# Causal mask of the second attention block: from a product on TensorE to an addition by VectorE in the score banks

## The chip, the cores and the metric

The kernel runs on one core of a Trainium2 chip. The metric is the device time of one execution in microseconds (us), as the median of several runs; smaller is better.

## The reference

One layer stack over x of shape (1, 1024, 256), float32 throughout: attention a, a quantised feed-forward block, attention b, the same feed-forward block again, each with a layer norm ahead and a residual. The change concerns attention b, a latent attention with 16 heads. What matters of it, for one head:

```
q = concat(q_c, rope(q_r)); k = concat(k_c, rope(k_r))          # 128 + 64 wide
scores = (q @ k.T) / sqrt(192)
scores = where(key > query, -inf, scores)                       # causal
probs = softmax(scores);  attn = probs @ v
```

The kernel folds the key's latent projection into the query, so that a score is a product over 128 rows with one key that all heads share, and the value is the 64-wide latent `c_tok`.

## The kernel before

**Steps and pairs.** The function `attention` (L114 on) is called for attention b with two heads at a time (`hu = 2`). A step is one head and one tile of 128 queries; it needs the scores of the query tile `qt` against the first (qt + 1) * 128 keys. The order of the 128 steps is: pair of heads, query tile 0 to 7, head of the pair. So a pair of heads is 16 steps, 0 to 15, which grow from 128 to 1024 keys, and the whole runs over 8 pairs. Below, steps are counted within a pair.

**A step's work.** TensorE (PE) makes the scores in PSUM, three passes (q_hi k_hi, q_hi k_lo, q_lo k_hi) of up to 512 columns for each bank (L180), and then adds the causal mask to the last 128 columns with a fourth product: identity times a bfloat16 mask of 0 and -1e30, accumulated on the scores (L182). VectorE (DVE) takes the negated row maximum out of PSUM (L229). ScalarE (ACT) takes exp(scores - maximum) into `prob_b`, with the row sum (L255). PE transposes the probabilities in blocks of 128 (L191), up to four blocks into a bank; the even-numbered banks of transposes are copied out by ACT (L247), the odd-numbered by DVE (L232). When both heads of a tile are through, PE multiplies them by `c_tok` (L204), and DVE copies the result (L237).

**Banks and orders.** Scores rotate through four banks; a step of over 512 keys takes two, so its scores wait until the exponential two steps back is done (`before`, a wait on `exp`). Transposes alternate between banks 4 and 5; each waits until the copy two banks back is out (`out_even`, `out_odd`). PE turns the probabilities of step i - 2 after the scores of step i. Each engine runs its instructions in the order in which they are written; in one round DVE's order is: the maximum of step i, the odd copy of the step turned in this round, the copy of the result, then the query work.

**Query work.** `QueriesB` makes the queries of the next pair between the steps. A half query of 512 columns is made by PE (L1657 to L1659, bank 7) in steps 0, 3, 6 and 9 (3, 5, 7 and 9 in the first pair); ACT copies its rotary part (L1676), DVE multiplies by the cosine (L1669), SyncE moves the rotary halves by DMA, and GpSimd (POOL) finishes the rotation (L1713, L1717). After steps 12 and 15, ACT rounds the finished query (`hi`, L1732) and DVE takes the remainder (`lo`, L1740). Ahead of step 0 of the first pair the queries of the first two heads are made in halves (L1687, L1691 and L1705 on DVE). The last pair has no query work beside it.

Of the kernel before, what the change touches and what calls it, by code (L numbers as in the profile page):

```python
# [33 lines left out]
P = 128  # L34
# [71 lines left out]
def attention(nc, ctx, k, name, hu, passes, value, width, lag_short, pool_unit=None, extra=None):  # L106
# [6 lines left out]
    s = Stage(ctx, nc, name)  # L113
    units = [(g, qt) for g in range(NH // hu) for qt in range(NT)]  # L114
    steps = [(u, j) for u in range(len(units)) for j in range(hu)]
    qt_of = [units[u][1] for u, _ in steps]
# [5 lines left out]
    turn_steps, n = [], 0  # L122
    while n < NS:
        i = len(turn_steps)
        m = max(n, min(NS, i + 1 - (lag_short if i < NS and n_ch[i] == 1 else 2)))
        turn_steps.append(range(n, m))
        n = m
# [9 lines left out]
    def turns(i):  # L137
        return turn_steps[i] if i < len(turn_steps) else ()

    def scores_of(i):  # L140
        return k.ps[:, first_ch[i] % 4:first_ch[i] % 4 + n_ch[i], :].rearrange("p a b -> p (a b)")[:, 0:(qt_of[i] + 1) * P]

    def probs_of(i, c0, c1):
        at = (first_ch[i] % 6) * BANK
        return k.prob[:, :, :].rearrange("p a b -> p (a b)")[:, at + c0:at + c1]
# [4 lines left out]
    def even(n):  # L150
        return (n + 1) // 2

    def odd(n):
        return n // 2

    with nc.Block() as block:

        @block.tensor
        def _(pe):
            if extra is not None:  # L160
                extra.pe_first(pe)
            for i in range(rounds):
                if i < NS:
                    u, j = steps[i]
                    qt = qt_of[i]
                    if extra is not None:
                        extra.pe(pe, i)
                    if pool_unit is not None:
                        pe.wait_ge(s("q_masked"), 2 * (u + 1))
                    before = sum(1 for m in range(i) if first_ch[m] < first_ch[i + 1] - 4)  # L170
                    if before:
                        pe.wait_ge(s("exp"), before)
                    nk = (qt + 1) * P
                    for c0 in range(0, nk, BANK):
                        n = min(BANK, nk - c0)
                        out = k.ps[:, first_ch[i] % 4 + c0 // BANK, 0:n]
                        last = c0 + n == nk
                        ps = passes(i, u, j, qt)
                        for m, (q, kk) in enumerate(ps):
                            ins = pe.matmul(out, q, kk[:, c0:c0 + n], start=(m == 0), stop=(m == len(ps) - 1 and not last))  # L180
                        if last:
                            ins = pe.matmul(out[:, n - P:n], k.ident_bf[:, :], k.mask_bf[:, :], start=False, stop=True)  # L182
                    ins.then_inc(s("scores"), 1)
                for i2 in turns(i):
                    pe.wait_ge(s("exp"), i2 + 1)
                    for ch in range(n_ch[i2]):
                        n = first_ch[i2] + ch
                        if n >= 2:
                            pe.wait_ge(s("out_even" if n % 2 == 0 else "out_odd"), n // 2)
                        for b in range(4 * ch, min(4 * ch + 4, qt_of[i2] + 1)):  # L190
                            ins = pe.transpose(k.ps[:, 4 + n % 2, (b % 4) * P:(b % 4 + 1) * P],  # L191
                                               probs_of(i2, b * P, (b + 1) * P), k.ident[:, :])
                        ins.then_inc(s("turned"), 1)
                if i in pv_at:
                    u = pv_at[i]
                    g, qt = units[u]
                    n = first_ch[hu * u + hu]
                    pe.wait_ge(s("out_even"), even(n))
                    pe.wait_ge(s("out_odd"), odd(n))
                    if u >= 1:  # L200
                        pe.wait_ge(s("o_out"), u)
                    for b in range(qt + 1):
                        for jj in range(hu):
                            ins = pe.matmul(k.ps[width * jj:width * (jj + 1), 6, 0:P], value(b, g * hu + jj),  # L204
                                            k.pT[:, u % 2, jj, b * P:(b + 1) * P], start=(b == 0), stop=(b == qt))
                    ins.then_inc(s("pv"), 1)

        def take_out(eng, i2, parity, copy):

            u, j = steps[i2]  # L210
            for ch in range(n_ch[i2]):
                n = first_ch[i2] + ch
                if n % 2 != parity:
                    continue
                eng.wait_ge(s("turned"), n + 1)
                if u >= 2:
                    eng.wait_ge(s("pv"), u - 1)
                w = (min(4 * ch + 4, qt_of[i2] + 1) - 4 * ch) * P
                copy(k.pT[:, u % 2, j, ch * BANK:ch * BANK + w], k.ps[:, 4 + parity, 0:w])

        @block.vector
        def _(dve):
            if extra is not None:
                extra.dve_first(dve)
            for i in range(rounds):
                if i < NS:
                    dve.wait_ge(s("scores"), i + 1)
                    u, j = steps[i]
                    dve.tensor_reduce(k.nmax[:, qt_of[i], units[u][0] * hu + j:units[u][0] * hu + j + 1], scores_of(i), AX.X, ALU.max,  # L229
                                      negate=True).then_inc(s("max"), 1)  # L230
                for i2 in turns(i):
                    take_out(dve, i2, 1, lambda o, a: dve.tensor_copy(o, a).then_inc(s("out_odd"), 1))  # L232
                if i - 1 in pv_at:
                    u = pv_at[i - 1]
                    g, qt = units[u]
                    dve.wait_ge(s("pv"), u + 1)
                    dve.tensor_copy(k.oT[:, g, qt * P:(qt + 1) * P], k.ps[:, 6, 0:P]).then_inc(s("o_out"), 1)  # L237
                if extra is not None and i < NS:
                    extra.dve(dve, i)

        @block.scalar
        def _(act):
            if extra is not None:
                extra.act_first(act)
            for i in range(rounds):
                for i2 in turns(i):
                    take_out(act, i2, 0, lambda o, a: act.activation(o, a, ACT.Copy).then_inc(s("out_even"), 1))  # L247
                if i < NS:
                    nk = (qt_of[i] + 1) * P
                    u, j = steps[i]  # L250
                    h = units[u][0] * hu + j
                    act.wait_ge(s("max"), i + 1)
                    if first_ch[i + 1] > 6:
                        act.wait_ge(s("turned"), first_ch[i + 1] - 6)
                    act.activation(probs_of(i, 0, nk), scores_of(i), ACT.Exp, bias=k.nmax[:, qt_of[i], h:h + 1],  # L255
                                   accum_out=k.den[:, qt_of[i], h:h + 1]).then_inc(s("exp"), 1)
                if extra is not None and i < NS:
                    extra.act(act, i)

        if pool_unit is not None:  # L260
            @block.gpsimd
            def _(pool):
                for u, (g, qt) in enumerate(units):
                    if u >= 2:
                        pool.wait_ge(s("scores"), hu * (u - 1))
                    pool_unit(pool, s, u, g, qt)
        if extra is not None:
            @block.gpsimd
            def _(pool):
                extra.pool(pool)  # L270

            @block.sync
            def _(sp):
                extra.sync(sp)
# [1739 lines left out]
```

## Time and profile before

| | us |
|---|---|
| median of 3 runs | 768.89 |
| lowest and highest | 766.79, 769.2 |
| the profiled execution, its own time | 771.93 |
| its span from first to last instruction | 770.2 |

Busy time over the whole span: PE 675.7 us, DVE 482.8, ACT 420.3, POOL 137.0. The changed stage, attention b, runs from about 332 to 650 us of the span. The rest of the span holds attention a, the two feed-forward blocks, the preparation of attention b and its output projection, which the change leaves alone. A matmul's duration in the trace is the time from its start to its result; matmuls are pipelined, so that the distance from one start to the next is what an instruction costs PE.

### The profile page before, as it was taken

How to read it: one execution, taken by the hardware profiler on the slowest of the kernel's cores; microseconds unless marked ns; L12 is line 12 of the kernel's file. 1: busy time of each engine (PE TensorE's matmuls, PEld its weight loads, DVE VectorE, ACT ScalarE, POOL GpSimd, SP SyncE). 2: the span in 40 equal slices, each digit the busy share in tenths (PEclk: the TensorE clock that was granted, in tenths of full speed). 3: DMA queues.
4: the chain of work that ended last, by engine and by line, in shares of the span. 5: the costliest groups of instructions: out<-in, count | busy, mean ns of one | idle time of the engine just before them, and what ended most of it. 6: DMA issues, size and time to landing. Idle time of an engine off the chain costs nothing. (4 is left out here: it accounts for less than half of the span.)

```text
span 770.2 us, 13259 instructions
## 1 busy us (share of the span) xinstructions
PE 675.7 (88%) x4948; PEld 471.3 (61%) x4948; DVE 482.8 (63%) x934; ACT 420.3 (55%) x866; POOL 137.0 (18%) x116
## 2 busy tenths in 40 slices
PE   3999889988688789869999999999999999487786
PEld 2655434434477648347777777767676877186675
DVE  4666788893866863365655565546564655865666
ACT  1556657785279532145556565646465645420794
POOL 4001211121223000004040312222222200521200
PEclk9999999999889999579999999999999999688798
DMA  3000200000480020000000101000000000000001
GB/s 123 1 2 3 83 30 2 3 3 1 111 308 1 21 65 1 17 21 19 10 20 2 28 2 28 2 14 15 16 14 15 14 2 1 1 0 1 1 1 55
DMA packets 11934, 20.33 MB, mean 26 GB/s; under 512 B 2688, under 2 KB 9088, under 8 KB 11744
## 3 DMA queue, kind: packets, MB, share of 16 engines
q1 hardware_dynamic: 11456, 18.64, 8.2%
q8 instruction: 40, 0.66, 0.3%
q10 hardware_dynamic: 416, 0.85, 0.3%
q14 instruction: 22, 0.18, 0.1%
HBM read 13.85 MB, written 1.05 MB: 19 GB/s over the span
## 5 line engine op out<-in xcount | busy, mean ns | idle before, releaser
L229 DVE TENSOR_REDUCE nmax<-banks 128x1 f32<-128x256 f32 (+7 forms) x128 | 96.5, 754 | 80.3 <-PE banks L182 79.7
L180 PE MATMUL banks<-k_hl,q_hl 128*128 128x512 f32 (+3 forms) x576 | 138.2, 367 | 6.6 <-DVE q_hl L1705 3.7
L255 ACT ACTIVATE prob_b<-banks,nmax 128x256 f32<-128x256 f32 (+7 forms) x128 | 94.9, 742 | 66.5 <-DVE nmax L229 65.0
L180 PEld LDWEIGHTS banks<-k_hl,q_hl 128*128 128x128 f32 x576 | 94.3, 191 | 34.3 <-issue 16.5
L761 DVE TENSOR_REDUCE nmp<-banks 128x2 f32<-128x1024 f32 (+3 forms) x96 | 87.8, 953 | 20.3 <-PE banks L650 14.1
L247 ACT ACTIVATE pT_b<-banks 128x512 f32<-128x512 f32 (+2 forms) x96 | 52.0, 542 | 70.7 <-PE banks L191 70.3
L191 PE MATMUL banks<-ident,prob_b 128*128 128x128 f32 x576 | 85.9, 276 | 0.3 <-ACT pT_b L247 0.3
L1713 POOL TENSOR_TENSOR swp<-swp,sin 64x1024 f32<-64x1024 f32 x14 | 33.3, 2376 | 272.8 <-DMA swp<-xn 272.8
L204 PE MATMUL banks<-pT_b,c_tok 128*64 128x128 f32 x1152 | 77.0, 278 | 0.6 <-DVE oT_b L237 0.5
L857 ACT ACTIVATE pT_a<-banks 128x512 f32<-128x512 f32 (+3 forms) x136 | 58.5, 482 | 29.5 <-PE banks L674 28.8
L204 PEld LDWEIGHTS banks<-pT_b,c_tok 128*64 128x64 f32 x1152 | 61.6, 136 | 11.1 <-issue 10.1
L191 PEld LDWEIGHTS banks<-ident,prob_b 128*128 128x128 f32 x576 | 61.7, 141 | 2.3 <-issue 0.7
L232 DVE COPY pT_b<-banks 128x128 f32<-128x128 f32 (+3 forms) x96 | 46.3, 483 | 5.6 <-PE banks L191 5.6
L555 POOL TENSOR_SCALAR_AFFINE_SELECT pT_a<-pT_a 128x512 f32<-128x512 f32 x32 | 22.6, 710 | 149.8 <-ACT pT_a L857 127.7
L674 PE MATMUL banks<-qT,kT 64*128 64x512 f32 (+3 forms) x192 | 40.9, 430 | 8.6 <-ACT pT_a L857 3.4
L1669 DVE TENSOR_TENSOR q<-banks,cos 128x512 f32<-128x512 f32 x32 | 22.1, 692 | 37.5 <-ACT xn L1676 37.5
L1170 PE MATMUL banks<-t_fc,xqT 128*128 128x512 f32 x128 | 39.6, 460 | 5.3 <-DVE xqT L1283 5.1
L1657 PE MATMUL banks<-cp,aw 128*128 128x512 f32 x64 | 38.9, 692 | 6.0 <-DVE q L1669 3.3
L674 PEld LDWEIGHTS banks<-qT,kT 64*128 64x128 f32 x192 | 19.0, 189 | 38.2 <-ACT pT_a L857 15.8
L688 PE MATMUL banks<-pT_a,v_a 128*32 128x512 f32 (+3 forms) x384 | 41.4, 512 | 0.8 <-ACT pT_a L857 0.4
L643 PE MATMUL banks<-kT,qT 64*128 64x512 f32 (+3 forms) x192 | 38.8, 415 | 3.0 <-DVE nmp L761 2.2
L1181 PE MATMUL banks<-t_pr,hT 128*128 128x256 f32 x256 | 38.5, 309 | 1.1 <-ACT o_raw L1212 1.1
(249 smaller groups left out, 1162.7 us busy)
## 6 DMA issues: line engine op xcount, KB each, us to landing
swp<-xn SPq DMA_DIRECT2D x28, 128.0 KB, 2.3
wT<-in_w_heads_turned SPq DMA_DIRECT2D x1, 3072.0 KB, 12.8
w_ob<-in_L_attn_b_W_o SPq DMA_DIRECT2D x1, 2048.0 KB, 18.0
xn<-in_w_fc_turned SPq DMA_DIRECT2D x1, 1024.0 KB, 4.9
tok<-in_w_proj_turned SPq DMA_DIRECT2D x1, 1024.0 KB, 8.9
w_idx<-in_L_attn_b_W_idx SPq DMA_DIRECT2D x1, 1024.0 KB, 5.0
out<-x SPq DMA_DIRECT2D x8, 128.0 KB, 1.8
w_qkv<-in_L_attn_a_Wqkv ACTq DMA_DIRECT2D x1, 768.0 KB, 5.4
```

Of the source, the lines that this page charges most:

```text
L180: ins = pe.matmul(out, q, kk[:, c0:c0 + n], start=(m == 0), stop=(m == len(ps) - 1 and not last))
L191: ins = pe.transpose(k.ps[:, 4 + n % 2, (b % 4) * P:(b % 4 + 1) * P], probs_of(i2, b * P, (b + 1) * P), k.ident[:, :])
L204: ins = pe.matmul(k.ps[width * jj:width * (jj + 1), 6, 0:P], value(b, g * hu + jj), k.pT[:, u % 2, jj, b * P:(b + 1) * P], start=(b == 0), ...
L229: dve.tensor_reduce(k.nmax[:, qt_of[i], units[u][0] * hu + j:units[u][0] * hu + j + 1], scores_of(i), AX.X, ALU.max, negate=True).then_inc ...
L232: take_out(dve, i2, 1, lambda o, a: dve.tensor_copy(o, a).then_inc(s("out_odd"), 1))
L247: take_out(act, i2, 0, lambda o, a: act.activation(o, a, ACT.Copy).then_inc(s("out_even"), 1))
L255: act.activation(probs_of(i, 0, nk), scores_of(i), ACT.Exp, bias=k.nmax[:, qt_of[i], h:h + 1], accum_out=k.den[:, qt_of[i], h:h + 1]).then ...
L674: pe.matmul(exp_bank(i, j)[:, 0:BANK - q0], k.kT[r, 2 * g + p, kt * P:(kt + 1) * P], k.qT[r, 2 * g + p, half * BANK + q0:(half + 1) * BANK ...
L688: ins = pe.matmul(summed()[32 * j:32 * j + 32, q0:BANK], k.v_a[:, kt, 4 * g + j, :], k.pT[:, i % w.SLOTS, j, 0:BANK - q0], start=(kt == 0) ...
L761: dve.tensor_reduce(k.nmp[:, u % 2, ch, qt % 4, 2 * p:2 * p + 2], max_banks(i)[:, :, 0:n], AX.X, ALU.max, negate=True).then_inc(s("max"), 1)
L857: act.activation(out[:, j, :], exp_bank(i, j)[:, 0:BANK - q0], ACT.Exp).then_inc(s("exp"), 1)
L1170: ins = pe.matmul(k.ps[:, 2 * (t % 2) + n, :], k.xqT[:, t % 3, part, a, :], k.t_fc[:, a, n * BANK:(n + 1) * BANK], start=(m == 0), stop=(m ...
```

## The change

The mask product leaves PE; the third score pass now ends the accumulation. DVE adds the mask to the 128 diagonal columns in PSUM, in place, and waits on itself for that result before it takes the maximum.

```diff
--- before.py
+++ after.py
@@ -174,12 +174,9 @@
                     for c0 in range(0, nk, BANK):
                         n = min(BANK, nk - c0)
                         out = k.ps[:, first_ch[i] % 4 + c0 // BANK, 0:n]
-                        last = c0 + n == nk
                         ps = passes(i, u, j, qt)
                         for m, (q, kk) in enumerate(ps):
-                            ins = pe.matmul(out, q, kk[:, c0:c0 + n], start=(m == 0), stop=(m == len(ps) - 1 and not last))
-                        if last:
-                            ins = pe.matmul(out[:, n - P:n], k.ident_bf[:, :], k.mask_bf[:, :], start=False, stop=True)
+                            ins = pe.matmul(out, q, kk[:, c0:c0 + n], start=(m == 0), stop=(m == len(ps) - 1))
                     ins.then_inc(s("scores"), 1)
                 for i2 in turns(i):
                     pe.wait_ge(s("exp"), i2 + 1)
@@ -226,6 +223,9 @@
                 if i < NS:
                     dve.wait_ge(s("scores"), i + 1)
                     u, j = steps[i]
+                    diagonal = scores_of(i)[:, qt_of[i] * P:(qt_of[i] + 1) * P]
+                    dve.tensor_tensor(diagonal, diagonal, k.mask_bf[:, :], ALU.add).then_inc(s("masked"), 1)
+                    dve.wait_ge(s("masked"), i + 1)
                     dve.tensor_reduce(k.nmax[:, qt_of[i], units[u][0] * hu + j:units[u][0] * hu + j + 1], scores_of(i), AX.X, ALU.max,
                                       negate=True).then_inc(s("max"), 1)
                 for i2 in turns(i):
```

## Rows read from the trace of the kernel before

**Rows 1.** The page, busy time, share of the span and instructions of each engine.
```profile
PE 675.7 (88%) x4948; PEld 471.3 (61%) x4948; DVE 482.8 (63%) x934; ACT 420.3 (55%) x866; POOL 137.0 (18%) x116
```
**Rows 2.** Stretch of the third pair: length, busy us by engine, granted clock, DMA.
```profile
core 0: us, PE busy (x) PEld busy (x) DVE busy (x) ACT busy (x) POOL busy (x), PEclk, DMA share, GB/s
414.48:454.94 40.46, 40.21 (x322) 29.73 (x321) 23.06 (x43) 23.16 (x50) 9.53 (x4) 1.00 0.06 14
```
**Rows 3.** Waits, 332 to 650 us: who for whom, total us, times, longest.
```profile
DVE nmax L229 <- PE banks L182: 79.7, 60, 2.4
...
PE banks L1657 <- DVE q L1669: 3.3, 3, 1.8
```
**Rows 4.** Groups by form, 332 to 650 us: count, busy us, mean ns, idle before.
```profile
L182 PE MATMUL banks<-mask_bf,ident_bf 128*128 128x128 bf16 x128 | 29.8, 233 | 0.0
...
L1669 DVE TENSOR_TENSOR q<-banks,cos 128x512 f32<-128x512 f32 x28 | 19.4, 692 | 27.3 <-ACT xn L1676 27.3
...
L229 DVE TENSOR_REDUCE nmax<-banks 128x1 f32<-128x128 f32 x16 | 4.5, 283 | 0.6 <-PE banks L182 0.5
```
**Rows 5.** Timeline, a dependent pair on DVE: start, us, engine, line, [idle before].
```profile
329.62 0.69 DVE L1687 TENSOR_TENSOR swp<-swp,sin 64x512 f32<-64x512 f32 x1
...
330.34 0.69 DVE L1691 TENSOR_TENSOR q<-q,swp 64x512 f32<-64x512 f32 x1
```
**Rows 6.** Timeline, third pair, steps 12 to 15 (442 to 450 us).
```profile
442.47 0.23 PE L182 MATMUL banks<-mask_bf,ident_bf 128*128 128x128 bf16 x1
...
442.53 0.83 PE L191 MATMUL banks<-ident,prob_b 128*128 128x128 f32 x6
...
444.86 1.04 ACT L1732 ACTIVATE q_hl<-q 128x1024 fp32r<-128x1024 f32 x1
...
445.94 1.22 DVE L1740 TENSOR_TENSOR q_hl<-q,q_hl 128x1024 fp32r<-128x1024 f32 x1 [1.58 <-ACT q_hl L1732]
...
447.08 1.08 DVE L229 TENSOR_REDUCE nmax<-banks 128x1 f32<-128x896 f32 x1
...
448.08 0.41 DVE L232 COPY pT_b<-banks 128x256 f32<-128x256 f32 x1
...
449.10 0.19 ACT L255 ACTIVATION_READ_ACCUMULATOR prob_b<-banks,nmax 128x1 f32 x1
...
449.35 1.64 PE L180 MATMUL banks<-k_hl,q_hl 128*128 128x512 f32 x6 [0.25 <-ACT prob_b L255]
```
**Rows 7.** Timeline, third pair, steps 9 to 11 (435 to 440 us).
```profile
435.41 0.83 DVE L229 TENSOR_REDUCE nmax<-banks 128x1 f32<-128x640 f32 x1 [1.55 <-PE banks L182]
...
437.91 0.69 DVE L1669 TENSOR_TENSOR q<-banks,cos 128x512 f32<-128x512 f32 x1 [1.07 <-ACT xn L1676]
...
438.52 0.95 DVE L229 TENSOR_REDUCE nmax<-banks 128x1 f32<-128x768 f32 x1
439.38 0.28 DVE L232 COPY pT_b<-banks 128x128 f32<-128x128 f32 x1
...
439.46 0.71 PE L191 MATMUL banks<-ident,prob_b 128*128 128x128 f32 x5
```
**Rows 8.** Timeline, start of the stage: first maximum, first long wait of PE.
```profile
332.95 0.29 DVE L229 TENSOR_REDUCE nmax<-banks 128x1 f32<-128x128 f32 x1 [0.52 <-PE banks L182]
...
340.15 1.10 PE L1657 MATMUL banks<-cp,aw 128*128 128x512 f32 x2 [1.84 <-DVE q L1669]
```
**Rows 9.** Timeline, steps 7 to 9; the turn of a pair; the last pair's start.
```profile
433.08 0.19 ACT L255 ACTIVATION_READ_ACCUMULATOR prob_b<-banks,nmax 128x1 f32 x1
...
434.06 0.73 PE L180 MATMUL banks<-k_hl,q_hl 128*128 128x512 f32 x2
...
455.68 0.28 DVE L229 TENSOR_REDUCE nmax<-banks 128x1 f32<-128x128 f32 x1
...
456.48 0.69 DVE L232 COPY pT_b<-banks 128x512 f32<-128x512 f32 x1 [0.51 <-PE banks L191]
...
456.78 1.10 PE L191 MATMUL banks<-ident,prob_b 128*128 128x128 f32 x8
...
617.78 0.52 PE L180 MATMUL banks<-k_hl,q_hl 128*128 128x128 f32 x3 [1.14 <-issue]
```

## The prediction, made before the changed kernel was run

> **What bounds the kernel now.** I read the page first: PE is the busiest engine [rows 1]. Then stretches: in the third pair of heads PE works 40.21 of 40.46 us at the full clock (2.4 GHz), while DVE works 23.06 and ACT 23.16 [rows 2]. The pairs follow one another alike. So attention b is bound by PE, and by shares alone a mask that moves from PE to DVE is a gain. The waits then say how close the other engines are: DVE waits 79.7 us in all for the mask product, which is room of its own, but PE too waits, in few places [rows 3]. So I went along the timeline and asked, for each wait of PE, how late its releaser is. There a pair shows two tight places that decide the answer.
>
> **What is removed.** 128 mask products. Each has a duration of 0.233 us [rows 4], but it is pipelined: the next transpose starts 0.06 to 0.07 us after it (442.47 to 442.53 [rows 6]). I take m = 0.067 us: 128 x 0.067 = 8.6 us, if PE never waits longer than before. The score signal also comes 0.07 earlier, since the third pass now gives it; as PE's later work moves by the same 0.07, this alone leaves every distance between signal and need as it was.
>
> **What is added.** An addition of 128 columns, one input and the output in PSUM. No row shows DVE writing PSUM. The nearest rows are the product with the cosine, out of PSUM, 0.692 us for 512 columns, and the maximum over 128 columns, 0.283 us [rows 4]. The line through them is 0.147 + 0.136 per 128 columns, so an addition of 128 takes 0.28 to 0.29; I take 0.293 for a second operand. Behind it stands a wait on DVE's own signal. A dependent pair starts 330.34 - 329.62 - 0.69 = 0.03 after the end of the one before [rows 5]. So the maximum, and everything queued on DVE behind it, comes a = 0.293 + 0.034 = 0.33 us later per step. Bounds: columns that cost nothing, a = 0.147 + 0.034 = 0.18; a write to PSUM that pays the fixed part again, a = 0.293 + 0.147 + 0.034 = 0.47. I take 0.33, as two rows of PSUM reads agree on it.
>
> On that wait one rule counts the other way. Without a wait, DVE's next instruction starts 0.08 before the end of the last one (438.52 + 0.95 = 439.47 against 439.38 [rows 7]), with one 0.03 after it. The Trainium skill, "VectorE: DVE Perf Modes", section "The DRAIN you can't avoid", says a semaphore between Vector operations costs nothing extra. Read so, a would be about 0.293 - 0.08 = 0.21 (a rival below); the rows speak for 0.33.
>
> **Where the addition is free.** In steps 1 to 6, and in most of the last pair, PE's needs come 1 us or more after their releasers, and DVE idles before most maxima: there 0.33 hides behind PE's scores and transposes. POOL's rotation and the SyncE transfers wait on ACT's copies, move by the same few tenths and are needed several us later.
>
> **Where it is not free.** At a held place the loss is (additions on the chain) x a + (masks PE no longer does meanwhile) x m - (room now). A signal of ACT lets PE go 0.05 after it (449.10 + 0.19 to 449.35 [rows 6]); I take that off the room.
>
> *Steps 12 to 15, 7 pairs.* The chain starts with the scores of step 12: maximum, exponential, ACT's `hi` (444.86), DVE's `lo` (445.94), which stands in DVE's queue ahead of the maximum of step 13 (447.08), then the exponential, and PE already waits for it: 449.35, idle 0.25 by its record [rows 6]. Room 0. Two additions, and the masks of steps 13 and 14: 2a + 2m = 0.66 + 0.13 = 0.79. The odd copy behind the maximum (448.08) holds PE's transposes by as much; that is the same delay, not another. x 7 = 5.5 us.
>
> *Steps 9 to 11, 7 pairs.* The chain starts with the maximum of step 9 (435.41): exponential, ACT's copy, DVE's cosine product (437.91), maximum of step 10 (438.52), odd copy (439.38 to 439.66). PE's fifth transpose from 439.46, at 0.11 each, is in the odd bank: 439.90 [rows 7]. Room 0.24 - 0.05 = 0.19. Loss 2a + 2m - 0.19 = 0.60. x 7 = 4.2 us.
>
> *Steps 6 to 9, 6 pairs.* Again two maxima (steps 6 and 7) around a cosine product; the exponential ends at 433.27, PE needs it at 434.06 [rows 9]. Room 0.73; loss 0.66 + 0.13 - 0.73 = 0.06, x 6 = 0.4.
>
> *Turn of a pair, 7 times.* `lo` of the second head stands ahead of the maximum of step 0 (455.68 to 455.96), and the odd copy at 456.48 could have started at 455.88: room 0.60. The copy ends at 457.17, the transpose that needs its bank starts at about 456.78 + 0.47 = 457.25: room 0.03 more [rows 9]. Loss 0.79 - 0.63 = 0.16, x 7 = 1.1.
>
> *Start of the stage.* DVE is continuously occupied from the first maximum (332.95) until the cosine product that lets PE start its product at 340.15, for which PE waits 1.84 [rows 8]. Four additions lie on it and four masks: 4a + 4m = 1.6. Two more waits on the cosine follow, in the total of 3.3 [rows 3], one maximum each: 2(a + m) = 0.8. Together 2.4.
>
> *Start of the last pair.* PE waits 1.14 for `lo` [rows 9], as no query product fills the time: a + m = 0.4.
>
> **The sum.** 5.5 + 4.2 + 0.4 + 1.1 + 2.4 + 0.4 = 14.0 us lost against 8.6 saved: +5.4 us. The profiled execution took 771.93, 3.0 above the median; the same sum on it gives 777.3 and a span of 775.6. On the median of 768.89 it is 774.3 us. The stretch of one middle pair should go from 40.46 to 40.46 - 16 x 0.067 + 0.79 + 0.60 + 0.06 + 0.16 = 41.00.
>
> With the bounds of a: at 0.18 the first two losses are 0.49 and 0.31, steps 6 to 9 and the turn cost nothing, the start 1.5, in all 7.4, which is -1.2 us: 767.7. At 0.47 they are 1.07, 0.89, 0.34 and 0.45, the start 3.2, the last pair 0.5, in all 22.6, +14: 782.9. A gain beyond 8.6 is excluded, as nothing else is taken away. The break-even lies near a = 0.22.
>
> **Rivals.**
> 1. *The addition is hidden everywhere, PE alone decides* (the other side). Place: the two held places of each pair. For it: DVE is busy 23 of 40.5 us, and 16 additions make that 28. Against: PE is already released by DVE's chain at 449.35. If ACT and DVE catch up there, 768.9 - 8.6 = 760.3. For faster by over 0.3% a must be under about 0.15 or one of the two places must lose nothing. Chance 0.10.
> 2. *The wait on itself costs nothing*, a = 0.21. Losses 0.55 and 0.37 x 7 = 6.4, start 1.7, last pair 0.3: 8.4 against 8.6, 768.7. It is the reading of the skill's section named above. For it: DVE has idle time; against: rows 5. Chance 0.12.
> 3. *The clock falls at the start.* PE's idle time before 340.15 grows from 1.84 to about 3.4 us, and a fall to 1.2 GHz would double about one step of PE work (40.5 / 16 = 2.5 us): 774.3 + 2.5 = 776.8. For it: this is the longest wait that the change makes. Against: no row shows a fall behind a wait of this size. Chance 0.10.
> 4. *The addition is dear* (a near 0.47, the write to PSUM pays twice): up to 782.9. Chance 0.06.
> 5. The forecast, a between 0.28 and 0.36: 771.7 to 776.3, likeliest 774.3. Chance 0.62.
>
> **How the numbers follow.** What a measurement here can tell from no change is about 0.3%, 2.3 us. Slower: cases 3, 4 and 5, less the lower rim of 5: 0.76. Same: case 2 and that rim, 0.14. Faster: case 1, 0.10. The range of 8 in 10 leaves out case 1 and the far end of case 4: 768.5 to 779.5.
>
> **What would show it.** After: no L182 product; 128 additions of 0.28 to 0.30 in the stage; the maximum starting 0.03 after each; PE's busy share in a pair lower, with waits on ACT's exponential before step 15 of about 1.0 us and before the odd transposes of steps 9 and 12; a middle pair of 41.0 us; PE's wait at the stage's first query product about 3.4 instead of 1.84. Wrong would be: a pair of 39.3 us, or additions under 0.2 us. Most of the risk lies in a, with a weight of about 40 (additions on held chains) on the time, and in whether the loss of steps 9 to 11 is as full as the room of 0.19 says.

## The result, and the profile after

The changed kernel takes 775.23 us (median of 4 runs, 774.83 to 777.16) against 767.84 for the kernel before (4 runs, 765.68 to 769.2). The ratio is 1.0101, with a 95% interval of 1.0074 to 1.0128: slower by 1.0%, which is 7.8 us (the two medians alone lie 7.4 apart). The forecast was 774.3 us, a loss of 5.4 on the median of then. A second set of runs of the same code (e9 below) gave 1.0123 (1.0082 to 1.0163).

In the changed kernel the scores stand at L179, the transposes at L188, the value product at L201 and the addition at L227. The page after, its engine row; then the stretch of the third pair of heads, as in [rows 2].

```profile
PE 667.9 (86%) x4820; PEld 468.2 (61%) x4820; DVE 518.7 (67%) x1062; ACT 423.4 (55%) x866; POOL 136.6 (18%) x116
```
```profile
core 0: us, PE busy (x) PEld busy (x) DVE busy (x) ACT busy (x) POOL busy (x), PEclk, DMA share, GB/s
414.61:456.14 41.53, 39.77 (x305) 29.87 (x305) 27.57 (x59) 23.68 (x50) 9.51 (x4) 1.00 0.06 14
```

PE is busy for less (39.77 us, 40.21 before) in a pair that is longer (41.53, 40.46 before). What it lost is waiting: 1.76 us of it idle, against 0.25. DVE has 4.5 us more work and is still idle for a third of the pair. Neither engine is full: what sets the pair now is the order in which DVE gets to things.

The waits of PE in the stage (waiter, releaser, total us, times, longest), and the addition's group by form (count, busy, mean ns, idle before):

```profile
PE banks L188 <- DVE pT_b L232: 8.0, 14, 0.7
...
PE banks L201 <- DVE oT_b L237: 3.2, 9, 0.6
PE banks L179 <- ACT prob_b L255: 1.8, 7, 0.3
```
```profile
L227 DVE TENSOR_TENSOR banks<-banks,mask_bf 128x128 f32<-128x128 f32 x125 | 36.8, 294 | 55.4 <-PE banks L179 55.3
```

The first row is the transposes that wait for a bank, twice in each of seven pairs: the two places that the forecast named. The second row shown, the value product that waits for the copy of the result, is one that it did not name. An addition takes 0.294 us, the 0.293 taken (the view begins at 332 us and so lacks the first three).

The held place of steps 12 to 15 in the timeline after, which answers to [rows 6]:

```profile
446.86 1.23 DVE L1740 TENSOR_TENSOR q_hl<-q,q_hl 128x1024 fp32r<-128x1024 f32 x1 [1.58 <-ACT q_hl L1732]
...
448.01 0.29 DVE L227 TENSOR_TENSOR banks<-banks,mask_bf 128x128 f32<-128x128 f32 x1
448.33 1.09 DVE L229 TENSOR_REDUCE nmax<-banks 128x1 f32<-128x896 f32 x1
...
449.34 0.41 DVE L232 COPY pT_b<-banks 128x256 f32<-128x256 f32 x1
...
449.81 0.55 PE L188 MATMUL banks<-ident,prob_b 128*128 128x128 f32 x3 [0.67 <-DVE pT_b L232]
...
450.61 1.66 PE L179 MATMUL banks<-k_hl,q_hl 128*128 128x512 f32 x6 [0.25 <-ACT prob_b L255]
```

From the start of the remainder to the start of the maximum it was 1.14 us before and is 1.47 now: the addition (0.29) and the 0.03 behind it. PE stops at the odd transposes first (0.67), and then, as before, for the exponential (0.25). The forecast's sign was one wait of about 1.0 for the exponential before step 15; it came as these two.

**Where the time went, by parts of the stage.** I lined up the start of every step's scores and transposes in both traces, from step 2 of the fifth pair to step 2 of the sixth, and took the shift of the one against the other (us, negative is earlier than before):

```
                         after   e4     e3     e2     e5     e6    e12
scores of step 5         -0.24  -0.23   0.00  -0.23   0.01  -0.23  -0.23
scores of step 6         +0.06  -0.31   0.29  -0.26   0.17   0.28   0.15
scores of step 9         -0.04  -0.42   0.32  -0.47   0.17   0.18   0.06
transposes of 9, first   -0.24  -0.61   0.32  -0.68   0.17  -0.01  -0.14
transpose of 9, odd      +0.37   0.19   0.80  -0.69   0.17  -0.02  -0.15
scores of step 12        +0.46   0.25   0.89  -0.64   0.17  -0.02  -0.15
transposes of 12, first  +0.24   0.02   0.90  -0.87   0.17  -0.28  -0.41
transpose of 12, odd     +1.04   0.84   1.57  -0.72   0.15  -0.31  -0.44
scores of step 15        +1.05   0.84   1.57  -0.72  -0.40  -0.87  -0.99
transposes of 15, first  +0.92   0.70   1.55  -0.86  -0.42  -1.04  -1.16
transpose of 15, odd     +1.01   1.00   1.59  -0.86  -0.42  -0.93  -1.05
scores of step 2, next   +1.03   1.02   1.61  -0.87  -0.42  -0.91  -1.03
```

The first column is the change (the others are experiments, below). Between the jumps it falls by 0.07 a step, the mask product that PE no longer does. The jumps, with the 0.07 saved on the way added: 0.37 from step 5 to 6, 0.61 at the odd transpose of step 9, 0.80 at that of step 12, and small ones at the turn of the pair.

By parts: first scores to step 9, 21.2 us before and 25.4 after (24.4 in the second profile of after); steps 9 to 15 of the first pair +1.0; each further pair with query work +1.05; the last pair 36.7 before, 38.5 and 38.4 after. The stage as a whole goes from 319.9 and 320.3 us in two profiles of before to 333.3 and 332.2 in two of after: 12 to 13 us. But what follows the stage, where no code differs, took 118.3 and 118.9 in the profiles of before, and 114.5 twice in those of after:

```profile
651.80:770.10 118.30, 86.19 (x553) 72.11 (x551) 77.90 (x158) 57.16 (x102) 23.95 (x21) 0.84 0.03 10
```
```profile
659.02:773.50 114.48, 82.50 (x553) 68.66 (x551) 77.97 (x158) 56.94 (x102) 23.92 (x21) 0.88 0.03 10
```

(The columns are those of [rows 2]; the first row is of before, the second of after.) The granted clock is 0.88 of full speed there in place of 0.84. Over all fourteen profiles of this document this part takes 117.9 to 118.9 us where the clock is at 1.2 GHz for 38.6 to 39.0 us of it, and 114.5 to 115.1 where it is so for 26.3 to 29.7. Both kinds occur with additions (long in e3, e4, e6 and e7, short in e9, e10 and e12) and without any (long in e1, short in e2, e5 and e11), so the 4 us are no gain of the change. Ahead of the stage, where no code differs either, it is 331.9 and 326.5 us before, 325.8 and 329.7 after. So the net of 7.8 us is 12 to 13 lost in the stage and about 4 given back behind it, where the clock's low stretches happened to be shorter.

### The profile page after: what moved, and what is told of

It reads as the page before. It is cut to its first block and busy times, and to the rows that moved or that the text cites. A ratio compares the mean times of both kernels' runs of the same rounds, so it can differ in the third digit from the quotient of the medians.

```text
span 773.6 us, 13131 instructions
## 1 busy us (share of the span) xinstructions
PE 667.9 (86%) x4820; PEld 468.2 (61%) x4820; DVE 518.7 (67%) x1062; ACT 423.4 (55%) x866; POOL 136.6 (18%) x116
## 3 DMA queue, kind: packets, MB, share of 16 engines
HBM read 13.85 MB, written 1.05 MB: 19 GB/s over the span
## 5 line engine op out<-in xcount | busy, mean ns | idle before, releaser
L179 PE MATMUL banks<-k_hl,q_hl 128*128 128x512 f32 (+3 forms) x576 | 139.1, 370 | 7.5 <-DVE q_hl L1705 4.2
L179 PEld LDWEIGHTS banks<-k_hl,q_hl 128*128 128x128 f32 x576 | 94.7, 192 | 35.6 <-issue 11.6
L188 PE MATMUL banks<-ident,prob_b 128*128 128x128 f32 x576 | 90.2, 279 | 8.6 <-DVE pT_b L232 8.0
L201 PE MATMUL banks<-pT_b,c_tok 128*64 128x128 f32 x1152 | 78.0, 280 | 3.6 <-DVE oT_b L237 3.2
L188 PEld LDWEIGHTS banks<-ident,prob_b 128*128 128x128 f32 x576 | 68.2, 142 | 20.1 <-DVE pT_b L232 12.3
L227 DVE TENSOR_TENSOR banks<-banks,mask_bf 128x128 f32<-128x128 f32 x128 | 37.7, 294 | 55.9 <-PE banks L179 55.7
L201 PEld LDWEIGHTS banks<-pT_b,c_tok 128*64 128x64 f32 x1152 | 63.1, 138 | 14.9 <-issue 12.9
L555 POOL TENSOR_SCALAR_AFFINE_SELECT pT_a<-pT_a 128x512 f32<-128x512 f32 x32 | 22.5, 707 | 149.5 <-ACT pT_a L857 126.5
L232 DVE COPY pT_b<-banks 128x128 f32<-128x128 f32 (+3 forms) x96 | 46.1, 480 | 2.4 <-PE banks L188 2.4
L688 PE MATMUL banks<-pT_a,v_a 128*32 128x512 f32 (+3 forms) x384 | 43.4, 533 | 0.8 <-ACT pT_a L857 0.4
L674 PEld LDWEIGHTS banks<-qT,kT 64*128 64x128 f32 x192 | 19.2, 193 | 39.5 <-ACT pT_a L857 16.6
L1170 PE MATMUL banks<-t_fc,xqT 128*128 128x512 f32 x128 | 36.3, 430 | 4.6 <-DVE xqT L1283 4.6
```

What stands on the lines that cost most here:

```text
L674: pe.matmul(exp_bank(i, j)[:, 0:BANK - q0], k.kT[r, 2 * g + p, kt * P:(kt + 1) * P], k.qT[r, 2 * g + p, half * BANK + q0:(half + 1) * BANK ...
L688: ins = pe.matmul(summed()[32 * j:32 * j + 32, q0:BANK], k.v_a[:, kt, 4 * g + j, :], k.pT[:, i % w.SLOTS, j, 0:BANK - q0], start=(kt == 0) ...
L1170: ins = pe.matmul(k.ps[:, 2 * (t % 2) + n, :], k.xqT[:, t % 3, part, a, :], k.t_fc[:, a, n * BANK:(n + 1) * BANK], start=(m == 0), stop=(m ...
```

## The experiments

Each was timed over 5 rounds against the kernel before on the same chip; a time in us beside a ratio is the ratio applied to the median of before. The time of the same kernel spreads by about 1% from run to run, in e3, e10 and e12 by up to 1.8%, and from profile to profile the clock's low stretches lie differently; the length of a middle pair repeats within 0.1 us in one profile, with two exceptions (one pair of 42.2 in e10, one of 39.85 in e6). So the verdict on a mechanism is read from the pair, and the gain from the ratio. The step that the forecast got wrong, to which some of these experiments are addressed, is the copy of the value product's result; it is told in the next section.

**e1, the kernel before, again.** No edit.

> The kernel before, unchanged, for a second profile of it. The theory that the clock's low stretches fall differently in each execution: a middle pair of heads is again 40.46 us long, but the low stretches lie elsewhere, and the parts of the span outside the middle pairs differ by some us from the first profile, with the first wait of TensorE at the start of the stage near 1.8 us. The rival, that the program fixes where the clock falls: the same low stretches as in the first profile. Time within 0.3% of before by both.

Ratio 0.9998 (0.9977 to 1.0019). Pairs of 40.45 to 40.49. Low stretches moved: the query preparation just before the stage ran at half clock for 30.7 us in the first profile and for 6.8, 3.4 and 6.8 in this one, and the stage began at 326.5 in place of 331.9 us of the span. So parts outside the pairs differ by some 5 us with no edit at all.

**e2, no mask at all.**

```diff
-                        if last:
-                            ins = pe.matmul(out[:, n - P:n], k.ident_bf[:, :], k.mask_bf[:, :], start=False, stop=True)
```

(The third pass then ends the accumulation, as in the changed kernel. The kernel leaves the causal mask out.)

> Neither the mask product nor the addition: the causal mask of attention b is left out, everything else is as before. It prices the removal alone. My theory (0.067 us per product, but what is held by VectorE's chain stays held): the place before step 15 keeps 0.13 of the saving, a middle pair goes from 40.46 to 39.5 us, and the whole is 7.2 us faster, about 761. Rival (the product costs TensorE its weight load too, about 0.11 us each): a pair of 38.8 and 13 us faster. Rival (the product was hidden): no change.

Ratio 0.9892 (0.9865 to 0.9919), 8.3 us less; a middle pair of 39.63, expected 39.5:

```profile
413.97:453.60 39.63, 39.31 (x305) 29.81 (x304) 23.01 (x43) 23.17 (x50) 9.51 (x4) 1.00 0.06 14
```

The column e2 falls by 0.07 a step and gives 0.15 back before the odd transposes of step 12, as expected of a place that DVE and ACT hold and not PE. So 0.067 per product is right, and this is the whole that the removal can give in this order: 16 x 0.067 = 1.07 us per pair, of which 0.23 stay held and 0.84 are gained.

**e3, product and addition both.**

```diff
                     dve.wait_ge(s("scores"), i + 1)
                     u, j = steps[i]
+                    diagonal = scores_of(i)[:, qt_of[i] * P:(qt_of[i] + 1) * P]
+                    dve.tensor_tensor(diagonal, diagonal, k.mask_bf[:, :], ALU.add).then_inc(s("masked"), 1)
+                    dve.wait_ge(s("masked"), i + 1)
```

> The mask product stays on TensorE and VectorE adds the mask as well (the mask is counted twice, -2e30 in place of -1e30). It prices the addition alone. My theory (0.33 us on each held chain): losses of 0.65 before step 15, 0.47 before the odd transposes of step 9, about 0.3 where the value product of steps 5 and 7 waits for the result copy, nothing elsewhere in a pair: a pair of 41.9 us, start of the stage 2.0 longer, in all 12 us slower, about 780. Rival (VectorE has the room, TensorE alone sets the time): within 0.3% of before.

Ratio 1.0226 (1.018 to 1.0271), 17 us more, where 12 were expected (in its profile the stage is 14 us longer, and the medians lie 14 apart); a middle pair of 42.10 (41.9 expected):

```profile
413.33:455.43 42.10, 40.77 (x322) 29.84 (x321) 27.64 (x59) 23.65 (x50) 9.51 (x4) 1.00 0.06 14
```

Its column has the jumps alone: 0.29 at step 6, 0.48 at the odd transpose of step 9, 0.67 at that of step 12. The second and third are the 2a - 0.19 and 2a of the forecast (0.47 and 0.65). DVE works 27.64 of 42.10 us in it, so its total work is not what sets the time. First scores to step 9 took 23.1 us, 1.5 to 1.9 more than in the two profiles of before; here the clock did not fall again in it.

**e4, the result copy ahead of the addition.** In the round's order on DVE:

```diff
             for i in range(rounds):
+                if i - 1 in pv_at:
+                    u = pv_at[i - 1]
+                    g, qt = units[u]
+                    dve.wait_ge(s("pv"), u + 1)
+                    dve.tensor_copy(k.oT[:, g, qt * P:(qt + 1) * P], k.ps[:, 6, 0:P]).then_inc(s("o_out"), 1)
                 if i < NS:
                     dve.wait_ge(s("scores"), i + 1)
...
-                if i - 1 in pv_at:
-                    u = pv_at[i - 1]
-                    g, qt = units[u]
-                    dve.wait_ge(s("pv"), u + 1)
-                    dve.tensor_copy(k.oT[:, g, qt * P:(qt + 1) * P], k.ps[:, 6, 0:P]).then_inc(s("o_out"), 1)
```

> The changed kernel with one more edit: VectorE's copy of the result of the value product stands ahead of the addition and the maximum of the round, not behind them. My theory (the half microsecond per pair that the forecast did not have is the value product of steps 5 and 7 waiting for this copy): a middle pair goes from 41.5 to about 41.0 us, 3.5 us less than the changed kernel in all, some 4 us (0.5%) slower than before. Rival (the same delay comes back at the next tight place): the pair stays at 41.5 and the time at that of the changed kernel.

Ratio 1.0107 (1.0083 to 1.0132), a middle pair of 41.52: no gain, the rival. The table tells both halves of it. The jump at step 6 is gone (-0.31 in place of +0.06), so the value product did wait for this copy. But the copy now stands ahead of the maximum in the other rounds too (timeline of e4; L227 is the result copy there, L232 the addition, L237 the odd copy; the maximum, L234, stands between the last two):

```profile
443.90 0.69 DVE L1669 TENSOR_TENSOR q<-banks,cos 128x512 f32<-128x512 f32 x1 [1.07 <-ACT xn L1676]
...
444.51 0.28 DVE L227 COPY oT_b<-banks 128x128 f32<-128x128 f32 x1
444.71 0.29 DVE L232 TENSOR_TENSOR banks<-banks,mask_bf 128x128 f32<-128x128 f32 x1
...
446.24 0.33 PE L188 MATMUL banks<-ident,prob_b 128*128 128x128 f32 x1 [0.66 <-DVE pT_b L237]
```

The copy puts 0.20 (444.51 to 444.71) between the cosine product and the addition of step 10, and the jump at the odd transpose of step 9 grows from 0.61 to 0.80; at the last odd transpose it grows from 0.09 to 0.30.

**e5, the query work of DVE one round later, mask product kept.**

```diff
-        for m in self.work(i)[0]:
+        late = self.work(i - 1) if i else ([], [])
+        for m in late[0]:
             self.cosine(dve, m)
-        for h in self.work(i)[1]:
+        for h in [h for h in late[1] if h % 2 == 0] + [h for h in self.work(i)[1] if h % 2 == 1]:
             self.lo(dve, h)
```

> The kernel before (mask product on TensorE), with the query work of VectorE put one round later: the cosine product, and the remainder of the first head (step 12 becomes 13), now stand behind the maximum they used to delay. My theory (before the change TensorE already waits 0.5 us before step 15 for the chain over the remainder and the maximum of step 13): that wait goes, a middle pair is 39.97 in place of 40.47 us, in all 3.5 us faster, about 0.45%. Rival (TensorE's waits come back elsewhere): a pair of 40.4 to 40.5, no change.

A middle pair of 40.05, expected 39.97; ratio 0.9983 (0.9953 to 1.0014), inconclusive. The wait before step 15 is gone: the column goes from +0.15 to -0.40 there, and its maximum of step 13 no longer stands behind the remainder. The start of the stage cost what the pairs gained: 23.6 us to step 9, with a low stretch of the clock that lasted 6.8 us into it. (e11 below, with a stretch as long and the order of before up to step 9, took 22.4, so that some 1.2 us of the start are due to this order.)

**e6, the same order with the addition.** The edit of e5 on the changed kernel.

> The changed kernel (addition on VectorE) with the same reordering. It takes away what makes the two large held places, steps 9 to 11 and 12 to 15. My theory: the losses of 0.6 and 0.8 us there go, those of the value product of steps 5 and 7 (0.5) and of the turn of the pair (0.2) stay: a middle pair of 39.5 us against 41.5 of the changed kernel and 40.0 of the same order with the mask product; with the start of the stage some 2 to 4 us longer, in all 3 to 5 us faster than before. Rival (the addition costs what it costs wherever the order puts it, as VectorE's total work sets the time): a pair within 0.3 us of 41.5.

A middle pair of 39.54, expected 39.5 and against 41.53 with the same 128 additions:

```profile
417.32:456.86 39.54, 39.00 (x305) 29.81 (x305) 27.51 (x59) 23.55 (x50) 9.50 (x4) 1.00 0.06 14
```

Both large jumps are gone from its column, with DVE as busy as in the changed kernel (27.51 and 27.57). So the addition costs only where it stands on a chain that PE waits for; the one at step 6 is left. The ratio is 1.0001 (0.9975 to 1.0027), where a gain of 3 to 5 us was expected: the start took 25.5 us and the last pair 38.8, both with a low stretch of 3.4 us in them.

**e7, the addition in steps 0 to 8 of the first pair alone.** Addition if `i < 9`, otherwise the product.

> The addition on VectorE in steps 0 to 8 of the first pair alone, the mask product in all other 119 steps. The forecast had 1.8 us for this part; in the profile of the changed kernel it took 4.2 us more than before, with a low stretch of the clock in it. Theory 1 (chain alone): first score to step 9 goes from 21.2 to about 23.1 us. Theory 2 (the longer wait of TensorE also brings the clock down): 24 to 25.5 us, a low stretch that begins after the start of the stage, and a time 0.3 to 0.5% above before. Pairs stay at 40.47 by both.

Ratio 1.005 (1.0019 to 1.008), 3.8 us; 24.2 us to step 9, pairs unchanged (40.47 to 40.49). A low stretch of 3.4 us begins 10 us after the first scores. That is theory 2's number, of which e8, e9 and e10 speak further.

**e8, the addition only where there is room.** Addition in steps 1, 2, 3, 5, 8, 11, 14 of a pair from step 11 on, and in all of the last pair but its first step (its second step, which the expectation has with the product, has the addition too).

> The addition only where the room is: steps 1, 2, 3, 5, 8, 11 and 14 of each pair from step 11 on and all of the last pair but its first two steps; the mask product in all others. My theory (the loss lies in the held chains and nowhere else): the middle pairs go from 40.47 to 40.07 us, the last pair is 0.9 us shorter, in all 3.4 us faster, 0.4%. Rival (any addition on VectorE delays TensorE): a pair of 40.47 or more and no gain.

A middle pair of 40.16 (40.07 expected, 40.47 before). Seven products of 0.067 are gone, 0.47 us, and 0.31 of it came in: seven additions at these places cost 0.16 us per pair between them, where the 16 of the changed kernel cost 2.1 (41.53 less 40.46, and the 1.07 saved). Ratio 0.9987 (0.9958 to 1.0015): the 3.4 us are not to be seen in the time. Its start has no addition and yet took 24.0 us, with the clock low for its first 5.5 us and again from 8.9 us after the first scores. So a start like that also comes without additions.

**e9, the changed kernel, again.** No edit.

> The changed kernel, unchanged, for a second profile of it. Both theories of the clock expect middle pairs of 41.52 us. Theory 1 (the longer wait at the start brings the clock down each time): a low stretch between the second query product and step 9 again, first score to step 9 over 24 us. Theory 2 (the low stretches fall as they fall): with equal likelihood none there, and about 23.1 us.

Ratio 1.0123 (1.0082 to 1.0163). Pairs of 41.52 to 41.55. Again a low stretch in the start, and 24.4 us to step 9, as theory 1 has it:

```profile
340.00:346.80 6.80, 6.80 (x21) 4.03 (x19) 2.98 (x7) 2.43 (x7) 0.00 (x0) 0.50 0.13 31
```

**e10, the addition from step 9 on, the product in steps 0 to 8.**

> The mask product in steps 0 to 8 of the first pair, the addition on VectorE in all others; the complement of the run with additions in those nine steps alone. If what the start costs is due to the additions there: first score to step 9 is 21.2 to 21.5 us, the middle pairs 41.5, and the whole 2 to 4 us less than the changed kernel, some 4.5 us (0.6%) above before. Rival (it is not the additions): 23 us or more to step 9, and no gain on the changed kernel.

First scores to step 9: 21.2 us, as in the first profile of before, and no low stretch in the rest of the start. The stage took 328.5, 3.7 and 4.8 us less than in the two profiles of after; its last pair, without a low stretch too, took 37.2 against their 38.4 and 38.5. The ratio, 1.01 (1.0064 to 1.0137), does not show it; its runs spread from 770.9 to 784.7, so that the time is inconclusive and only the profile speaks.

**e11, the order of e5 from step 10 on, mask product kept.**

> The kernel before with VectorE's query work one round later from step 10 on, so that the start of the stage stays as it was (in the earlier run of this order it was 2.4 us longer). Middle pairs of 40.05 us, start to step 9 21.2 to 21.5, in all 2.9 us faster, 0.4%. Rival: the pairs gain and the time does not, as the rest of the span differs from run to run by as much.

Ratio 0.9936 (0.9913 to 0.996): 4.9 us less, 2.9 expected; pairs of 40.04 to 40.06. The start missed its expectation: 22.4 us to step 9 in place of 21.2 to 21.5, with the clock at 1.2 GHz for its first 6.8 us (3.6 and 4.6 in the profiles of before); the part behind the stage is one of the short ones. By its pairs (0.42 us each) the wait that was there before the change is worth half of what the mask product costs (0.84).

**e12, the version to which the runs point.** Addition from step 9 on (not in the first two steps of the last pair), the order of e11, and the copy ahead of the addition in rounds 4 and 6 of a pair only:

```diff
+    def ahead(i):
+        return i >= 16 and i % 16 in (4, 6)
...
+    def on_dve(i):
+        return i >= 9 and i not in (112, 113)
...
```

> The addition on VectorE from step 9 on (the first two steps of the last pair keep the product), the query work one round later from step 10 on, and the result copy ahead of the addition in rounds 4 and 6 of a pair alone, where the value product waits for it. My theory (no held place is left but the turn of a pair): a middle pair of 39.0 us, under the 39.6 of the kernel without any mask, the start as before, in all some 10 us faster, about 758. Rival (the copy ahead of the maximum returns its gain, as it did when it was put ahead in all rounds): a pair of 39.5 and 762.

Ratio 0.9866 (0.9814 to 0.9918), 10.3 us less than before (six runs, 752.8 to 764.5, median 761.9; the medians lie 7.7 apart). A middle pair, and what PE waited for in its step 6:

```profile
414.31:453.68 39.37, 39.02 (x305) 29.77 (x304) 28.07 (x59) 23.55 (x50) 9.53 (x4) 1.00 0.06 15
```
```profile
426.15 1.10 PE L1674 MATMUL banks<-cp,aw 128*128 128x512 f32 x2 [0.35 <-DVE q L1686]
```

39.37 us, where 39.0 were expected and 39.5 by the rival, to which it is nearer; the median, too, is the rival's 762 and not the 758 expected. The column still rises by 0.38 before step 6, but for another reason: the value product no longer waits there, and the query product behind it waits 0.35 us for the cosine product (L1686), which the later order puts behind the addition and the maximum. In e5 and e11, without the addition, that costs 0.16. The 0.35 are all that PE is idle in this pair (39.02 of 39.37). The start, expected as before, took 22.4 us, with the clock low for its first 6.6. The pair is still shorter than the 39.63 of the kernel with no mask at all in the old order, with DVE busier (28.07) than in the pairs of the others. No run has the new order and no mask.

## Why the forecast came out, and which of its steps did not

**The removal.** 0.067 us per product: confirmed by the column of e2. Of the 8.6 us a pair with query work keeps 0.23 held, 1.6 in seven pairs, where e2's expectation had 0.9; what is left, 7.0, lies within the interval of the measured 8.3 (6.2 to 10.4).

**The addition.** a = 0.294 + 0.034, confirmed by its group and by 448.01 to 448.33 in the timeline. The rival by which the wait on itself is free falls by the same rows: the maximum starts 0.03 after the end of the addition (0.033 to 0.035 in all 128 steps), where an unlinked instruction starts 0.08 ahead of it. The Trainium skill, "VectorE: DVE Perf Modes", section "The DRAIN you can't avoid", has the semaphore cost nothing extra in a row of eight copies; here it costs about 0.12 us (a start 0.034 behind the end, against 0.083 ahead of it), and the measurement decides.

**Steps 12 to 15 and 9 to 11.** Forecast 0.79 and 0.60, measured 0.80 and 0.61. That both are due to DVE's order was shown by e6, which takes away that order and keeps all additions. That PE is not limited by DVE's total work was shown by e6 and e12, where DVE works as much or more and the pair is shorter. The turn of the pair, forecast 0.16, was 0.17; steps 6 to 9, forecast 0.06, came to nothing, as PE arrived there late already.

**The step that failed: "In steps 1 to 6 ... PE's needs come 1 us or more after their releasers".** I had looked at the exponentials and the odd and even copies, not at the third thing that DVE gives back, the result copy (L237), which frees the one bank of the value product. In rounds 5, 7 and 11 it is needed soon, and it stands behind the addition and the maximum of the round before. Round 5 of the third pair, first before, then after:

```profile
425.30 0.28 DVE L237 COPY oT_b<-banks 128x128 f32<-128x128 f32 x1
...
425.77 0.44 PE L204 MATMUL banks<-pT_b,c_tok 128*64 128x128 f32 x4
```
```profile
425.13 0.56 DVE L229 TENSOR_REDUCE nmax<-banks 128x1 f32<-128x384 f32 x1
...
425.60 0.28 DVE L237 COPY oT_b<-banks 128x128 f32<-128x128 f32 x1
...
426.03 0.44 PE L201 MATMUL banks<-pT_b,c_tok 128*64 128x128 f32 x4 [0.32 <-DVE oT_b L237]
```

Before, PE did not wait, but the room was only some 0.04 us (a = 0.33 less the 0.29 lost in e3), not 1 us or more. It costs 0.37 + 0.10 + 0.09 = 0.56 us per pair, 3.4 us in the six pairs behind the first, and makes the pair 41.53 in place of the 41.00 forecast; in the last pair two such waits of 0.57 and 0.32 us follow. e4 shows it from both sides: with the copy in front, the waits of rounds 5 and 7 go, and the time comes back at the next held place. Of the 0.09 in round 11, 0.06 stays in e4, so that this part is not shown to be the copy's.

**The start and the clock.** Forecast 2.4 us lost less 0.6 saved. e3 prices the additions there without a further fall of the clock: 1.5 to 1.9 us, where the forecast's terms make 2.0 (6a). With the fall it is 3 to 4 net (25.4 and 24.4 against 21.2 and 21.5). Rival 3 had a chance of 0.10 and a price of 2.5 us, and a fall stands in both profiles of after; against e3 less its nine products (22.5 us) it cost, as an estimate, 2.9 and 1.9 us. The first profile of after:

```profile
335.09 2.04 PE L1657 MATMUL banks<-cp,aw 128*128 128x512 f32 x2 [2.36 <-DVE q L1669]
```
```profile
333.80:344.00 10.20, 8.91 (x22) 4.93 (x22) 4.43 (x10) 3.55 (x9) 0.00 (x0) 0.50 0.10 24
623.90:627.30 3.40, 3.40 (x24) 3.03 (x25) 2.06 (x6) 1.41 (x5) 0.00 (x0) 0.50 0.02 5
```

PE waited 2.36 us at the place of the 1.84 before, not the 3.4 forecast. The query product came 1.07 us later after the first scores than before (9.32 and 8.25), where four additions made 1.3 in the forecast, and PE itself came to it 0.55 later (6.96 and 6.41), since the clock stayed at 1.2 GHz for 4.6 us of the stage in place of 3.6; in e1, also with 4.6, PE came to it at 6.87. (Nor was DVE continuously occupied before, as the forecast has it: just ahead of the cosine product, at 339.31, it was idle for 0.55 us.) At 1.2 GHz the product then took 335.09 to 338.22, 3.1 us, against 1.7 before. The second row of the last fence is another fall, in the last pair, behind the wait for the remainder. That pair is 1.8 us longer in place of the 0.7 shorter that the forecast's terms make it (0.4 lost, 16 products saved). Only some 1.3 of that are the fall's: in e10, with the same additions there and no fall, it is still 0.5 longer, largely by the two waits for the result copy. Whether the additions bring these falls is not settled. For it: a second fall in the start in e4, e6, e7, after and e9, all with additions there, and none in the two profiles of before, e2, e5, e10, e11 and e12, all without (in e5 one begins 0.3 us behind the start of step 9). Against: e3 has the additions, the same wait of 2.36 us as after, and no second fall; e8 has no addition there, a wait of 1.71 like e1's, and a fall. So the length of that one wait, by which rival 3 argued, does not decide it.

**The sum.** With what the profiles show: start +2.9 to +4.2, first pair's rest +1.0, six pairs x 1.05 = +6.3, last pair +1.8, behind the stage -4: +8.0 to +9.3 for a measured 7.8. The forecast of 5.4 lacked the result copy (+3.4, and some +0.7 in the last pair) and the falls in the stage (+3 to +4), and did not have the 4 us that came back behind it. So its number is nearer than its parts: that errors of 4, of 3 to 4 and of 4 the other way left 2.4 is luck.

## What to carry to other kernels

Before work is moved to an engine that is "only 57% busy", walk through its queue and list everything that it gives back to the bound engine (here the maximum, the odd copy, the result copy, the cosine product and the remainder), each with its margin; an instruction of 0.33 us is free at one place and costs its full length at another, once for each time that it stands on the chain. If it costs, change the order before giving up the move: the same 16 additions of a pair cost 1.07 us net in the order they were given, and in that of e12 the pair is 1.09 us shorter than before (0.68 shorter than that order with the product). And look at the waits of the bound engine that are there before any change, since taking one of them away (e5, e11) was worth 0.4 us per pair by itself.

## What the runs showed of the hardware

- An addition by VectorE of 128 columns from PSUM into the same place in PSUM takes 0.294 us, within 0.01 us of what the line through reads of PSUM that write SBUF or one column gives (0.28 to 0.29).
- An instruction of VectorE that waits for the one before it starts 0.033 to 0.035 us after its end (128 additions and maxima); one that does not wait starts about 0.08 us before it.
- TensorE's clock stood at 1.2 GHz for 83 to 111 us of each of the fourteen profiled spans, at places that moved between two profiles of the same code; what follows the attention took 117.9 to 118.9 us in six of them and 114.5 to 115.1 in the other eight, with nothing in it changed. A single profile of this kernel can't place a difference under 5 us outside stretches at the full clock.
